# Slots of an attention and feed-forward layer put in another order on all engines

## The diff under test

Every engine now runs one function `slot(n)` for n from 0 to 261. Heads no longer begin in the slot of their own number: `START` begins the first at slot 5, two heads in each slot of `TWICE`, and the last at slot 250. All that hangs on a batch's last head (reciprocals, spreading, values, projection) is placed from that slot. The values are multiplied after every four heads instead of eight. TensorE's side work for the next batch is shifted by slots. `probs` has four buffers instead of three, `pT` eight heads instead of twelve, and three packed chunks are in flight instead of two. VectorE does the GELU product between the two maxima. Clearing `k_stack` goes from GpSimd to ScalarE, clearing `v_pad` from GpSimd to VectorE, the first chunk's load to ScalarE's queue; in the first batch ScalarE makes `i_hi`. In the last batch the attention is added ahead of the feed-forward, and the output is stored in two halves.

```diff
-IN_FLIGHT = 2
-TILES = 2
-KEPT = 12
+IN_FLIGHT = 3
+KEPT = 8
...
+LAG, LATE = 5, 3
+TWICE = (17, 21, 25, 29, 33, 241, 243, 245, 247, 249)
+SLOTS = STEPS * B + 6
+
+
+def starts():
+
+    return [n for n in range(LAG, STEPS * B) for _ in range(1 + (n in TWICE))][:STEPS * B]
+
+
+START = starts()
+
+
+def heads_of(n):
+
+    return [h for h in range(STEPS * B) if START[h] == n]
+
+
+def last_head(b):
+
+    return START[STEPS * b + STEPS - 1]
...
             def transpose_pair(m):
 
                 sp.wait_ge(p_split, 2 * m + 2)
-                n = 2 * m
-                if n >= KEPT:
-                    sp.wait_ge(pv_done, (n - KEPT) // 8 + 1)
-                sp.dma_start_transpose(pT[:, n % KEPT:n % KEPT + 2, :, :].rearrange("p h c q -> p (h c) q"),
+                h = 2 * m
+                if h >= KEPT:
+                    sp.wait_ge(pv_done, (h - KEPT) // 4 + 1)
+                sp.dma_start_transpose(pT[:, h % KEPT:h % KEPT + 2, :, :].rearrange("p h c q -> p (h c) q"),
                                        p_pieces[:, m % PAIRS].rearrange("p h n -> p (h n)")).then_inc(pT_loaded[m % PAIRS], 16)
 
...
+            def slot(n):
+                b, i = divmod(n, STEPS)
+                for h in heads_of(n - 1):
+                    if h % 2 == 1:
+                        transpose_pair(h // 2)
+                if b == 0 and i in (2, 4, 6):
+                    load_chunk(i // 2 + 4)
+                if b == 0 and i == 5:
+                    load_tokens(2)
+                if b > 0 and i == 1 and b + 2 < B:
+                    load_tokens(b + 2)
+                if b < B and i == 3:
+                    load_residual(b)
+                late = LATE if b == 0 else 0
+                if b + 1 < B:
+                    if i == 8 + late:
+                        store_queries(b + 1)
+                    if i == 9 + late:
+                        store_keys(b + 1)
+                    if i == 10 + late:
+                        load_queries(b + 1)
+                    if i == 11 + late:
+                        load_keys(b + 1)
+                for done in range(B - 1):
+                    if n == last_head(done) + 13:
+                        store_out(done)
...
-            load_chunk(0)
             for c0, w in ((A_WK, wk), (A_WV, wv)):
                 sp.dma_start(aw[:, c0:c0 + D], w.rearrange("(c l) n -> c l n", c=1).to_broadcast([2, L, D])).then_inc(aw_loaded[1], 16)
             load_chunk(1)
+            load_tokens(1)
             load_chunk(2)
-            store_queries(0, 0)
-            store_keys(0, 0)
-
-            for rows in (slice(0, P // 2), slice(P // 2, P)):
-                half = rows.start // (P // 2)
-                sp.wait_ge(q_rows_stored, 16 * Q_STORES)
-                sp.dma_start(q_stack[rows, 0, :, :], stack_rows(q_dram, 0)[half]).then_inc(q_loaded, 16)
-                sp.wait_ge(k_rows_stored, 16 * K_STORES)
-                sp.dma_start(k_stack[rows, 0, half, :, :], stack_rows(k_dram, 0)[half]).then_inc(k_loaded, 16)
-            sp.wait_ge(xn_ready, TT)
-            load_tokens(1)
+            load_chunk(3)
+            store_queries(0)
+            store_keys(0)
+            load_queries(0)
+            load_keys(0)
+            load_chunk(4)
             sp.dma_start(aw[:, A_WO:A_END].rearrange("p (t n) -> p t n", t=2),
                          wo.rearrange("(t p) n -> p t n", t=2)).then_inc(aw_loaded[2], 16)
-            load_chunk(3)
-            load_chunk(4)
-            batch(0, 0, True, False)
-            for b in range(1, B - 1):
-                batch(b, b % 2, False, False)
-            batch(B - 1, 1, False, True)
-            transpose_pair(STEPS * B // 2 - 1)
-            store_out(B - 1)
-            sp.wait_ge(out_stored, 16 * B)
+            for n in range(SLOTS):
+                slot(n)
+            for t in range(TT):
+                sp.wait_ge(out_ready, B + t)
+                sp.dma_start(out_tok[B - 1][:, t, :], o_sb[:, D * t:D * t + D]).then_inc(out_stored, 16)
+            sp.wait_ge(out_stored, 16 * (B + 1))
...
+            def slot(n):
+                b, i = divmod(n, STEPS)
+                for h in heads_of(n - 1):
+                    pieces_lo(h)
+                for done in range(B):
+                    if n == last_head(done) + 2:
+                        widen(done)
+                    if n == last_head(done) + (6 if done == B - 1 else 7):
+                        attention_lo(done)
+                if 0 < n <= STEPS * B:
+                    intermediate_lo(n - 1)
+                if b == 0 and i % 2 == 0 and 0 < i // 2 and i // 2 + 1 < CHUNKS:
+                    weights_lo(i // 2 + 1)
+                if b == 0 and i == 2:
+                    inverse_deviation(1)
+                    norm_tokens(1, 0)
+                if b == 0 and i == 3:
+                    norm_tokens(1, 1)
+                if b + 2 < B and i == 14:
+                    inverse_deviation(b + 2)
+                if b + 2 < B and i in (14, 15):
+                    norm_tokens(b + 2, i - 14)
+
...
-            nc.gpsimd.memset(v_pad[:, :, :, :, :, :].rearrange("p c a t h d -> p (c a t h d)").bitcast(F32), 0.0).then_inc(const_ready, 1)
...
-            for o in range(2):
-                if o:
-                    pool.wait_ge(zeroed, 2 * o)
-                for par in range(2):
-                    nc.gpsimd.memset(k_stack[64 * (1 - o):64 * (1 - o) + 64, par, o].rearrange("p g n -> p (g n)").bitcast(F32), 0.0).then_inc(zeroed, 1)
-            pool.wait_ge(zeroed, 4)
...
+            def exponentials(h):
+                b, i = divmod(h, STEPS)
+                c = column_of(i)
+                if i == 0 and b > 1:
+                    act.wait_ge(recip_done, b - 1)
+                for t, (c0, c1) in enumerate(((0, P), (P, 3 * P))):
+                    act.wait_ge(max_done, 2 * h + t + 1)
+                    op = nc.scalar.activation(probs[:, h % 4, c0:c1], probs[:, h % 4, c0:c1], ACT.Exp, bias=nmax[:, h % 2, t:t + 1],
+                                              scale=-1.0, accum_out=rowsum[:, b % 2, t, c:c + 1])
+                op.then_inc(exp_done, 1)
+
+            def pieces_hi(h):
+
+                if h >= 2 * PAIRS:
+                    act.wait_ge(pT_loaded[h // 2 % PAIRS], pairs_moved(h // 2 % PAIRS, h // 2 * 2))
+                act.wait_ge(exp_done, h + 1)
+                hi_piece(p_pieces[:, h // 2 % PAIRS, h % 2, 0:3 * P], probs[:, h % 4, :], 1.0, p_hi_done)
+
...
+            def intermediate_hi(n):
+
+                if n > 3:
+                    act.wait_ge(down_done, n - 3)
+                act.wait_ge(inter_done, n + 1)
+                nc.scalar.activation(i_hi[:, n % 4, :], inter[:, n % 2, :], ACT.Copy).then_inc(i_hi_first, 1)
+
+            def slot(n):
+                b, i = divmod(n, STEPS)
+                late = LATE if b == 0 else 0
+                for done in range(B):
+                    if n == last_head(done) + 4:
+                        keep_spread(done)
+                    if n == last_head(done) + (6 if done == B - 1 else 7):
+                        attention_hi(done)
+                if b + 1 < B:
+                    if i == 2 + late:
+                        tokens_hi(b + 1)
+                    if i == 4 + late:
+                        latent_hi(b + 1)
+                    if i == 7 + late:
+                        queries_hi(b + 1)
+                    if i == 8 + late:
+                        keys_hi(b + 1)
+                    if i in (14, 15):
+                        values_hi(b + 1, i - 14)
+                if n in (3, 4):
+                    values_hi(0, n - 3)
+                heads = heads_of(n)
+                for h in heads[:1]:
+                    exponentials(h)
+                if n < STEPS * B:
+                    squares(n)
+                for h in heads[:1]:
+                    pieces_hi(h)
+                if 0 < n <= STEPS:
+                    intermediate_hi(n - 1)
+                if n < STEPS * B:
+                    tanhs(n)
+                for h in heads[1:]:
+                    exponentials(h)
+                    pieces_hi(h)
+                if b == 0 and i % 2 == 1 and i // 2 + 2 < CHUNKS:
+                    weights_hi(i // 2 + 2)
+                if n == STEPS - 2:
+                    weights_of_attention(2, 1, A_WO, A_END)
+
+            nc.scalar.dma_start(pk[:, 0, :], packed[:, 0, :]).then_inc(pk_loaded[0], 16)
+            nc.scalar.dma_start(sc[:, 0, :], scales[:, 0:1, :].to_broadcast([P // 16, 16, 3 * S])).then_inc(pk_loaded[0], 16)
+            act.wait_ge(zero_ready, 1)
+            for par in range(2):
+                for o in range(2):
+                    rows = slice(64 * (1 - o), 64 * (1 - o) + 64)
+                    op = nc.scalar.activation(k_stack[rows, par, o].rearrange("p g n -> p (g n)").bitcast(F32),
+                                              zero[rows, :].to_broadcast([64, H // 4 * S]), ACT.Copy)
+                op.then_inc(zeroed, 1)
...
```

(269 more changed lines are left out.)

330 lines of the change are left out of this document (109 added, 221 removed).

## The computation

```python
xn = layernorm(x)                      # x: 16 batches x 256 tokens x 256
x + attention(xn) + ffn(xn)

def attention(x):                      # 16 heads of 16, latent of 64
    q = x @ Wq; k = (x @ Wkv) @ Wk; v = (x @ Wkv) @ Wv
    mask = (ki <= qi) & ((qi - ki < 128) | (ki < 16))
    return concat(softmax(where(mask, q k^T / 4)) v) @ Wo

def ffn(x):                            # 2048 hidden, weights in 4 bits, a scale for each 32
    Wg, Wu, Wd = dequant(gate), dequant(up), dequant(down)
    return (gelu_tanh(x @ Wg.T) * (x @ Wu.T)) @ Wd.T
```

## The kernel as it stood

| | |
|---|---|
| time, median of 3 | 810.91 us (810.51 to 812.08) |
| profiled execution | 809.92 us, span 808.1 us |
| TensorE busy | 704.6 us (87%) |
| VectorE busy | 652.9 us (81%) |
| ScalarE busy | 594.3 us (74%) |
| GpSimd busy | 484.8 us (60%) |
| stores of the output issued | the first at 150.8 us, the last at 805.6 us |
| the last store but one issued | 780.31 us |

### One profiled run, no edit

One profiled execution on the slowest core, in us unless ns is written; L12 is line 12 of the kernel. 1 busy time (PEld: TensorE's weight loads), 2 busy tenths in 40 slices (PEclk: granted clock), 3 DMA queues, 4 the chain that ended last, 5 costly groups with the idle time before them and its releaser, 6 DMA issues.

```text
span 808.1 us, 21542 instructions
## 1 busy us (share of the span) xinstructions
PE 704.6 (87%) x7392; PEld 591.0 (73%) x7392; DVE 652.9 (81%) x2339; ACT 594.3 (74%) x1932; POOL 484.8 (60%) x616
## 2 busy tenths in 40 slices
PE   3166569999999989999999999999999999999995
PEld 1044458878787878788787878788787878788783
DVE  4577878888888788888888788888888787888883
ACT  2245568888787778887787788777887778787872
POOL 4355675565757576565756566565656576665663
PEclk9568999999999999999999999999999999999997
DMA  3745264747759495847648485947659584857553
GB/s 123 205 108 135 67 137 87 183 100 155 121 118 160 116 169 88 187 96 168 118 110 163 113 158 98 191 94 165 125 132 148 100 171 98 185 89 159 114 92 53
DMA packets 247537, 105.07 MB, mean 130 GB/s; under 512 B 203780, under 2 KB 241156, under 8 KB 247428
## 3 DMA queue, kind: packets, MB, share of 16 engines
q1 hardware_dynamic: 247428, 103.70, 62.4%
HBM read 32.37 MB, written 20.97 MB: 66 GB/s over the span
## 4 chain that ended last, share of the span: by engine, by line
PE 33%; DVE 26%; ACT 18%; issue 13%; DMA 6%; POOL 2%; SPq 1%; DVEq 0%; ACTq 0%; POOLq 0%
PE gu L784 15%; DVE probs L657 8%; PE acc L784 7%; ACT probs L476 4%; ACT probs L474 4%; DVE inter L678 4%; PE o_ps L901 4%; DVE chain L670 4%; PE m L784 3%; PE r_ps L784 3%; DVE chain L664 2%; DMA pT<-p_pieces 2%; PE sc_ps L784 2%; ACT p_pieces L413 2%; ACT chain L493 2%
## 5 line engine op out<-in xcount | busy, mean ns | idle before, releaser
L327 POOL TENSOR_TENSOR i_lo<-inter,i_hi 128x256 f16<-128x256 f32 x256 | 172.3, 673 | 283.6 <-DVE i_hi L686 283.6
L784 PE MATMUL gu<-xT_hi,w_hi 128*128 128x256 f16 x1024 | 283.7, 277 | 29.1 <-DVE inter L678 21.9
L784 PE MATMUL gu<-xT_lo,w_hi 128*128 128x256 f16 x1024 | 282.3, 276 | 0.0
L784 PE MATMUL gu<-xT_hi,w_lo 128*128 128x256 f16 x1024 | 282.1, 276 | 0.0
L334 POOL TENSOR_TENSOR p_pieces<-probs,p_pieces 128x384 f16<-128x384 f32 x256 | 235.8, 921 | 7.1 <-ACT p_pieces L413 7.1
L657 DVE CUSTOM_DVE_ANT_0 probs<-sc_ps,mask 128x128 f32<-128x128 f32 (+1 forms) x512 | 161.8, 353 | 59.0 <-PE sc_ps L784 42.3
L493 ACT ACTIVATE chain<-chain 128x256 f32<-128x256 f32 x256 | 105.9, 414 | 75.7 <-DVE chain L664 68.8
L784 PE MATMUL acc<-w_hi,i_hi 128*128 128x256 f16 x512 | 140.9, 275 | 9.6 <-POOL i_lo L327 9.5
L474 ACT ACTIVATE probs<-probs,nmax 128x128 f32<-128x128 f32 x256 | 102.5, 400 | 62.2 <-DVE nmax L657 44.5
L784 PEld LDWEIGHTS gu<-xT_hi,w_hi 128*128 128x128 f16 x1024 | 100.7, 98 | 64.1 <-DVE inter L678 33.0
L784 PE MATMUL acc<-w_lo,i_hi 128*128 128x256 f16 x512 | 140.7, 275 | 0.0
(11 more groups left out here) (77 smaller groups left out, 998.8 us busy)
## 6 DMA issues: line engine op xcount, KB each, us to landing
q_rows<-q_pieces SPq DMA_DIRECT2D x16, 512.0 KB, 3.4
k_rows<-k_pieces SPq DMA_DIRECT2D x32, 256.0 KB, 3.1
k_stack<-k_rows SPq DMA_DIRECT2D x32, 256.0 KB, 5.2
q_stack<-q_rows SPq DMA_DIRECT2D x15, 512.0 KB, 4.7
x_in<-x SPq DMA_DIRECT2D x16, 256.0 KB, 3.6
x_res<-x SPq DMA_DIRECT2D x16, 256.0 KB, 3.3
out<-o_sb SPq DMA_DIRECT2D x16, 256.0 KB, 2.8
pk<-packed SPq DMA_DIRECT2D x8, 384.0 KB
```

What stands on the lines that cost most here:

```text
L327: nc.gpsimd.tensor_tensor(i_lo[:, i % 4, :], inter[:, i % 2, :], i_hi[:, i % 4, :], ALU.subtract).then_inc(i_split, 1)
L784: op = nc.tensor.matmul(out_, w, m, start=begin and j == 0, stop=end and j == len(terms) - 1, skip_group_check=loose)
```

## On the chip

Faster: a run takes 4.9% less time than it did.

The changed kernel takes 771.67 us (770.89 to 772.54, 4 runs) against 811.48 us of the kernel before in the same comparison: ratio 0.9511, 95% interval 0.9494 to 0.9527, 39.8 us less. The profiled execution has a span of 769.9 us.

A forecast was written before the change was run, and what follows sets the result against it. Bounds: VectorE's weight decoding in the first batch, TensorE from 120 us on, the last attention alone at the end. 810.9 - 14 (start) - 6 (end) - 11 (middle) + 2 (delayed heads) = 782 us; predicted 780, range 760 to 800.

The forecast's parts named there:

- TensorE bounds the middle, and only its idle time can be won: From 120 us on: TensorE busy 455.41 of 480 us; reordering wins at most its idle time, about 33 us over 15 batches.
- About a third of the idle time goes there, 11 us, and 2 us come back by the delayed heads: Middle batches: spread side work and four-head values take 11 us; five delayed heads add 1 to 2 us on TensorE.
- The spread of TensorE's side work pays: Middle batches: the spread side work and the four-head values take perhaps a third of TensorE's idle time, 11 us.
- The first batch can begin 17.6 us earlier, at about 20 us, of which 14 us stay: Start: feed-forward slots begin without the keys, at about 20 us, not 37.6; with VectorE's decoding and clearing, 14 us count.
- The end gives 6 us net: End: the chain from 793.4 us goes, about 11 us, but 5.50 us of TensorE's work moves into the bound stage.
- The strongest way to slower: the new order puts a wait into every slot: Every slot: 0.15 us of wait in each of 240 slots is 36 us, about 818 us; slower given 0.05.

## Afterwards

### Why the prediction was right, and which of its terms were not

The main cause of the 39.8 us is one wait that the kernel before had at the start of every batch after the first: TensorE's first scores stood for the stacked keys, 22.5 us in 15 batches, about 1.4 us each time in the 12 of the middle (16.4 us) and 4.2 us in the second batch. Making, storing and loading the keys one slot earlier on all engines, with the output's store two slots later in the queue and nothing else, took the kernel from 809.82 to 786.96 us, 22.9 us less, and those 12 batches from 542.9 to 526.7 us. (The output's store was not moved by itself; that the wait was for the keys shows in the scores, which started 0.09 us after the keys' landing in each of the 15 batches.) The forecast of 780 us (760 to 800) held the 771.67 us and the direction, but it did not know this cause. That it came so near was luck in part, for its errors offset each other: cut into stages, the start gave 3.8 us more than its term and the middle 12.3 us more, the end 4.1 us less, and the delayed heads took 2.9 us more.

- *TensorE bounds the middle, and only its idle time can be won.* Right. It worked 514.9 us in 542.9 before and 515.6 us in 519.6 after.
- *About a third of the idle time goes there, 11 us, and 2 us come back by the delayed heads.* This was sized wrong. Its "about 33 us" of idle time for 15 batches of 45 us is 35 by its own rows (24.6 in 480), which changes little. But of TensorE's 28.0 us of idle time in the 12 batches 24.0 went, 86%, and the 12 batches gave 23.3 us. The share was guessed and not read: a list of the idle time by what follows it would have shown 16.4 of it before one matmul in each batch, which moves with one DMA. With the catching up in the second and third batch (4.9 us) the 14 batches gained 18.5 us against the forecast 9. The Trainium skill says in "Perfetto Trace Analysis", section "Per-instruction lifecycle: what the profiler-reported window actually captures", that on DMAs the entire data movement falls outside the window shown. The trace of the kernel before agrees: the keys' load shows 1.28 us to issue for both parts and lands a median of 5.2 us after issue, and in 14 of the 15 batches the wait for it is called "issue", with no DMA named.
- *The spread of TensorE's side work pays.* Partly. Meeting the values by four heads was worth 11.8 us on the kernel before, but mostly by filling the keys' wait with work (that wait shrank from 22.5 to 9.4 us over the 15 batches); once the keys came earlier it was worth 4.3 us (786.96 to 782.65 us).
- *The first batch can begin 17.6 us earlier, at about 20 us, of which 14 us stay.* The sum was nearly right, and that was luck. The first gate product came at 25.0 us and not at 37.9, 12.9 us earlier. The changed kernel is 17.8 us ahead at the second batch and, once the delayed heads are made up, 12.9 us at the fourth. But the early start by itself is only about half of that: with TensorE held at the start until the first keys are there, the changed kernel lost 5.2 us of its span (5.9 us between the medians, 8 by the ratios to the kernel before), since the first batch then ran 4.9 us faster. VectorE's decoding bounds that batch, as the prediction said, and went on for 4.98 us of the 10.7 us of wait. The keys a slot earlier put the fourth batch 6.4 us ahead by themselves (203.4 us and not 209.8), which makes up most of the rest.
- *The end gives 6 us net.* Too much. The stretch behind the last slot shrank from 16.7 to 8.4 us, but the last batch grew from 38.7 to 45.1 us: 1.9 us net. And the new end did not give even that: with the old end, but the keys a slot earlier and the values met by four heads, both stretches together took 53.4 us, in the changed kernel 53.5 us. The heads and values that leave the end go into a stretch where TensorE is busy, and the slots with two heads do not fill it: it worked 38.88 of 45.10 us there, and the 6.2 us of its idle time stood before scores that waited for VectorE's maxima. The windows view of the changed kernel, last batch and end:

```profile
716.40:761.50 45.10, 38.88 (x449) 31.72 (x437) 34.09 (x126) 33.29 (x111) 26.49 (x34) 1.00 0.50 92
761.50:769.90 8.40, 3.60 (x30) 2.50 (x28) 3.94 (x9) 1.32 (x3) 2.49 (x3) 1.00 0.09 31
```

- *The strongest way to slower: the new order puts a wait into every slot.* It did, and it cost next to nothing. The lightest slots went from 2.30 to 2.60 us from square to square, with VectorE's GELU product waiting for ScalarE's tanh. Waits of the changed kernel in its 12 batches (24.7 and 6.2 us in the kernel before):

```profile
ACT probs L491 <- DVE nmax L716: 50.6, 144, 0.4
DVE chain L729 <- ACT chain L509: 46.7, 169, 0.7
```

But a slot now has 2.60 to 2.89 us and none has 3.76 as before, and TensorE, whose work is 43 us in a batch, is what is waited for: a batch takes 43.3 us and not 45.2. Of the new waits 3.2 us in the 12 batches reached TensorE: it waits for VectorE's maxima before each batch's first scores.

The spans of the profiled executions make a ladder: 808.1 us before, 784.6 with the keys a slot earlier, 781.7 with the values by four heads as well, 775.1 for the changed kernel with its start held, 769.9 for the changed kernel.

What stays open: the step from 781.7 to 775.1. In it are 4.2 us in the 12 batches, between the kernel with earlier keys and values by four (523.8 us) and the changed one (519.6 us), which were not taken apart. VectorE's order, the fourth buffer of probabilities, the two halves of the projection and the other shifted side work are all in it. In the first batch the effect of TensorE's lower clock (0.81 in the changed kernel, 0.87 before), of the third packed chunk in flight and of the moved clearing was not tried.

### What to carry to other kernels

List the bound engine's idle time by the instruction that follows it before guessing how much a new order can win: a gap that stands once in each batch before the same matmul is one wait, and one transfer or one step made earlier removes it. A queue's entry can only go earlier if what feeds it does too; moving the keys' load in the queue alone, from behind a transpose to ahead of it, held that transpose back and cost 28 us, moving the whole line by a slot won 23. Work that is spread is worth most where it fills a wait, and most of that gain goes when the wait goes (11.8 us with the keys' wait there, 4.3 without).

### What the runs showed of the hardware

The order of entries in one DMA queue reached four engines. In the kernel before with only the keys' load put ahead of a transpose and the output's store behind that load (836.36 us against 808.66), the load's source had not landed and the load held the queue 2.2 us; the transpose behind both came 4.3 us later in its batch. Then ScalarE stood 4.36 us for its buffer, GpSimd 2.92 us for ScalarE's pieces, VectorE 4.21 us for ScalarE's tanh and TensorE 4.36 us for VectorE's product. About 2.3 us of each batch stayed, though the same bytes were moved (105.07 MB in both kernels) and the median transpose landed 3.8 us after its issue in both.

At the start of the changed kernel VectorE worked for 10.38 of 10.66 us. With TensorE held for 10.3 us there it worked for 4.98 us and then stood, and 5.2 us of the span were lost.

And in the last 16.7 us of the kernel before, with TensorE busy for 6.97 us, the mean granted clock was 0.66 (0.5 being 1.2 GHz and 1.00 being 2.4 GHz); in the last 8.4 us of the changed kernel it stayed at 1.00.
